# Loading the stacked parts and the maxima of the scores: five and one transfers for six and three

**Profile.** How to read it: one execution, slowest core, us unless ns; L and a number is a source line. 1 busy time by engine, 2 the same in 40 slices (tenths; PEclk the granted TensorE clock), 3 DMA queues, 4 the chain that set the end, 5 groups by cost and what they waited for, 6 DMA issues and landing times.

```text
span 431.1 us, 9594 instructions
## 1 busy us (share of the span) xinstructions
PE 361.5 (84%) x2688; PEld 266.4 (62%) x2688; DVE 295.2 (68%) x1075; ACT 260.8 (60%) x662; POOL 221.6 (51%) x316
## 2 busy tenths in 40 slices
PE   2785898898988899888887888238999999999785
PEld 2453555666656666555554455027998989888685
DVE  3458498999999999999989535704655655555222
ACT  2364478988888888888656642105566556555304
POOL 2133125366666866666755552501666676666700
PEclk9697599999999999999989999759999999999969
DMA  7446554654556554434730000333233323311178
GB/s 265 129 107 192 156 166 98 160 138 117 156 150 187 136 155 146 114 90 109 196 100 28 26 21 15 105 112 89 83 93 99 93 89 93 99 59 49 50 269 323
DMA packets 43226, 52.33 MB, mean 121 GB/s; under 512 B 8211, under 2 KB 35763, under 8 KB 43027
## 3 DMA queue, kind: packets, MB, share of 16 engines
q1 hardware_dynamic: 38214, 41.01, 33.6%
q0 software_dynamic: 4544, 9.38, 6.6%
q10 hardware_dynamic: 416, 1.33, 1.1%
HBM read 33.74 MB, written 19.76 MB: 124 GB/s over the span
## 4 chain that ended last, share of the span: by engine, by line
DVE 29%; PE 24%; ACT 19%; issue 13%; DMA 6%; SPq 3%; DVEq 2%; POOL 2%; ACTq 1%; POOLq 0%
DVE gT_both L1197 6%; DVE mneg L975 5%; PE PV L1264 4%; ACT rest L817 4%; DVE yb L1205 3%; ACT ys L826 3%; PE MX L1328 3%; DMA prob<-res 2%; ACT xT L810 2%; PE MX L1242 2%; PE W L1284 2%; PE W L1309 2%; PE W L1310 2%; ACT parts L664 2%; DVE st L982 2%
## 5 line engine op out<-in xcount | busy, mean ns | idle before, releaser
L975 DVE TENSOR_REDUCE mneg<-MX 128x2 f32<-128x512 f32 x128 | 83.6, 675 | 5.2 <-PE MX L1242 5.1
L615 ACT ACTIVATE prob<-EX 128x512 f32<-128x512 f32 x128 | 70.8, 598 | 11.0 <-PE EX L1252 9.5
L527 POOL DMA_INDIRECT slots<-rows,dest x64 | 63.3, 988 | 21.9 <-issue 15.1
L1242 PE MATMUL MX<-kst,qst 96*128 96x256 bf16 x256 | 50.4, 282 | 6.7 <-DMA kst<-qk_parts 3.4
L1252 PE MATMUL EX<-qst,kst 99*128 99x256 bf16 x256 | 46.4, 275 | 5.8 <-ACT prob L615 4.9
L1560 PE MATMUL W<-w2s,gT_both 128*128 x312 | 42.8, 280 | 3.1 <-DVE gT_both L1197 1.6
L1560 PEld LDWEIGHTS W<-w2s,gT_both 128*128 128x128 f32 x312 | 38.8, 191 | 9.4 <-issue 8.4
L601 POOL DMA_INDIRECT res<-ys,xt_more x36 | 35.3, 982 | 16.8 <-ACT ys L826 11.4
L1550 PE MATMUL EX<-xT,Ae_both 128*128 128x256 f32 x156 | 41.0, 386 | 0.0
L1189 DVE COPY Ae_both<-A 128x512 f32 x39 | 16.7, 429 | 32.9 <-PE PV L1550 19.7
L1252 PEld LDWEIGHTS EX<-qst,kst 99*128 99x128 bf16 x256 | 21.0, 98 | 23.6 <-ACT prob L615 18.1
(11 more groups left out here) (213 smaller groups left out, 831.8 us busy)
## 6 DMA issues: line engine op xcount, KB each, us to landing
qk_parts<-parts SPq DMA_DIRECT2D x16, 384.0 KB, 3.0
qst<-qk_parts SPq DMA_DIRECT2D x16, 192.0 KB
kst<-qk_parts SPq DMA_DIRECT2D x16, 192.0 KB
xt_more<-slots SPq DMA_DIRECT2D x18, 130.0 KB, 2.2
qst<-qk_parts SPq DMA_DIRECT2D x16, 128.0 KB
kst<-qk_parts SPq DMA_DIRECT2D x16, 128.0 KB
X<-res SPq DMA_DIRECT2D x4, 512.0 KB, 6.7
prob<-res SPq DMA_DIRECT2D x4, 512.0 KB, 7.5
```

The costliest lines, as they stand in the source:

```text
L527: pool.indirect_dma_start(out=slots, out_offset=bass.IndirectOffsetOnAxis(ap=dest[q][:, n, k:k + 1], axis=0), in_=rows[q][:, n, k, :], in_ ...
L615: act.activation(prob[:, h, :, :], EX[h % 2][:], ACT.Exp, scale=SCALE).then_inc(s["ex_ok"], 1)
L975: dve.tensor_reduce(mneg[p][:, 2 * pair:2 * pair + 2, k], MX[c % 2][:], AX.X, ALU.max, negate=True).then_inc(s["mx_ok"], 1)
L1242: mm = pe.matmul(MX[c % 2][:, u, :], stack(qst, b, h, k * P, P), stack(kst, b, h), start=True, stop=True)
```

**Timings so far.**

| what | value |
|---|---|
| time, median of 3 runs | 433.43 us (431.04 to 435.4) |
| the profiled execution: own time, span | 432.87 us, 431.1 us |
| busy over the span: PE, DVE, ACT, POOL | 84%, 68%, 60%, 51% |
| DVE busy, slices 8 to 18 of 40 | 90% or more in ten, 80% in one |
| 16 DMA engines' mean busy share, same slices | 40 to 60%, 70% in one |
| store of the parts, 384 KB, issue to landing | 3.0 us |
| row maxima, 128x512 to 128x2, x128 | 83.6 us, 675 ns each |
| exponentials, 128x512, x128 | 70.8 us, 598 ns each |
| packets of the main hardware queue | 38214, 41.01 MB |

**Reference program.**

```python
x = x + conv_attention(group_norm(x))          # per image
t = to_tokens(x)                               # 4096 tokens of 128
q, k, v = heads(ln(t) @ Wq.T), ...             # 8 heads of 16
attn = softmax(q @ k^T / 4)                    # per image and head: 256 x 256
t = t + (attn @ v) @ Wo.T
t = t + moe_top2_of_8(ln(t))                   # experts of width 256
```

**Change tried.** The three transfers of the maxima become one, with three rows as destination. The stacks are read by five transfers, of 64 and 32 rows (`qst`) and 32, 32 and 32 rows (`kst`), some of which read a part twice by a stride of zero; the order of the six pairs in the stack is another, the set of pairs is the same. A row is named as one run of 2048 elements where it was 8 runs of 256. The ring's index is a plain number, as in the unrolled loop it was already. The semaphore of the stacks is split in two by the parity of the image.

```diff
-LOADS = 6
+LOADS = 5
...
                     done(sp, s["mT_ok"], b + 1)
-                    for part in range(3):
-                        d = qst[STACK + part:STACK + part + 1, bass.ds(ring, 1), :]
-                        sp.dma_start(d.rearrange("p o (r t) -> p (o r) t", t=P),
-                                     mrow[q][part * H * TPB:(part + 1) * H * TPB, :]
-                                     ).then_inc(s["mrow_ld"], 16)
+                    sp.dma_start(qst[STACK:QROWS, ring, :].rearrange("a (r t) -> a r t", t=P), mrow[q][:]).then_inc(s["mrow_ld"], 16)
...
-                    src = scr[bass.ds(b, 1)].rearrange("o a (d h) t -> (o a d) h t", h=H)
-                    for dst, runs in ((qst, ((0, 3), (0, 2), (0, 1))), (kst, ((3, 6), (4, 6), (5, 6)))):
-                        row = 0
-                        for lo, hi in runs:
-                            n = (hi - lo) * HD
-                            sp.dma_start(dst[row:row + n, bass.ds(ring, 1), :].rearrange("p o (h t) -> p (o h) t", h=H),
-                                         src[lo * HD:hi * HD]).then_inc(s["stack_ld"], 16)
-                            row += n
+                    src = scr[b].rearrange("a (d h) t -> a d (h t)", h=H)
+                    half = 4 * HD
+
+                    def twice(v):
+                        return v.rearrange("(o a) d n -> o (a d) n", o=1).broadcast_to([2, v.shape[0] * HD, H * N])
+
+                    for dst, lo, hi, v in ((qst, 0, half, twice(src[0:2])), (qst, half, STACK, src[0:3:2]),
+                                           (kst, 0, half // 2, twice(src[4:5])), (kst, half // 2, half, twice(src[5:6])),
+                                           (kst, half, STACK, src[3:6:2])):
+                        sp.dma_start(dst[lo:hi, ring, :], v).then_inc(s[f"stack_ld{b % 2}"], 16)
...
-                    done(act, s["mrow_ld"], b - 1, 48)
+                    done(act, s["mrow_ld"], b - 1, 16)
...
-                    done(pe, s["stack_ld"], b + 1, 16 * LOADS)
+                    pe.wait_ge(s[f"stack_ld{b % 2}"], 16 * LOADS * (b // 2 + 1))
...
-                    done(pe, s["mrow_ld"], b + 1, 48)
+                    done(pe, s["mrow_ld"], b + 1, 16)
```

More of the change, by code:

```diff
@@ L358, in hybrid_block @@
             t1_mm T_ok bn1 agg1 nm1_ok ve1_ok rs1_ok nb1_ok tn1_ok t2_mm xnT_ok qk_mm hi_ok rest_ok
-            mid_ok lo_ok v_mm v_ok vaug_ok parts_st stack_ld mx_mm mx_ok mp0 mr0 mp1 mp2 mT_mm mT_ok
+            mid_ok lo_ok v_mm v_ok vaug_ok parts_st stack_ld0 stack_ld1 mx_mm mx_ok mp0 mr0 mp1 mp2 mT_mm mT_ok
             mrow_ld ex_mm ex_ok pv_mm oT_ok rden_ok onrm_ok ao_ok wo_mm t2_ok bn2 agg2 nm2_ok ve2_ok
```

**Predicted.** The prediction took VectorE to bound the kernel where the change acts, in a 13.03 us round without transfers. Gains of 0.6 + 0.3 + 0.4 = 1.3 us, less than the runs' scatter, gave 432.1 us, within 428.0 to 436.5 us.

**Outcome.** Slower: a run takes 40.2% more time than it did.

| | before | after |
|---|---|---|
| time, median of 10 runs each | 433.18 us | 607.56 us (604.44 to 613.45) |
| ratio, 95% interval | | 1.402 (1.396 to 1.408) |
| span of the profiled execution | 431.1 us | 605.6 us |
| mean granted clock of TensorE over the span | 0.945 | 0.807 |
| PE waiting for the stacks (`MX` waits for `kst`) | 3.4 us, 2 times | 144.6 us, 16 times |

`MX` is the product whose row maxima VectorE takes, the first that reads the stacks.

What follows compares the result with a forecast made beforehand.

Steps and rivals of the forecast that it cites:

- The change removes work from the SP queue alone; the bytes stay as they are.: SP queue: two of three maxima issues go, about 1.2 us an image, and one of six stack issues, 0.59 us.
- Larger pieces can only shorten the transfers a little.: Stack transfers at the start of the pipeline: pieces that land sooner give back perhaps 0.3 us.
- In the steady state nothing: the stacks are wanted some 8 us after the last issue, at 176.8.: Steady state: stack issues end at 168.89, the product reading them belongs to the next step, so fewer issues gain nothing.
- The strongest way to a slower time: a doubled outer dimension is spread over fewer engines, 508 us.: A 256 KB stack load on two DMA engines takes 16 us, 5 us late, about 15 images; over 1% slower: 0.12.
- The sum is 1.3 us.: TensorE's waits: for stacks at pipeline start, 0.6 us from one issue and 0.3 from earlier landing; for maxima 0.4 us.

**Why the prediction was wrong.**

I forecast 432.1 us (428.0 to 436.5) and no change; the kernel took 607.56 us, 1.402 times the time before.

**The main cause.** Each of the five new stack loads has a source with an outermost dimension of 2 (a part fetched twice by a stride of zero, or two parts that are not neighbours), and such a load is carried by two of the sixteen DMA engines. The profile after shows the DMA share at 0.13 to 0.14 (2 / 16 is 0.125) and 53 to 55 GB/s while TensorE waits for the stacks; the kernel before had 0.58 to 0.70 between 167 and 171 us, while its stacks were loaded. It was shown both ways. With the five loads cut into ten plain ones and all else of the change kept, the kernel took 433.62 us (ratio 0.9996, 0.9961 to 1.003). With an outermost 2 put into the six loads of the kernel before, by reading the rows of each part in another order and nothing twice, it took 598.56 us; with 4, 473.25; with 8, 436.02; with 16, 433.81. The last one (ratio 1.0017, 0.9996 to 1.0038) shows that what else this edit changes, the order and naming of the rows and a semaphore split in two, costs nothing that can be measured.

**"The change removes work from the SP queue alone; the bytes stay as they are."** This is the step that failed: it took the transfers' time as given by their bytes. The bytes did stay (52.33 and 52.32 MB), but the engines that carry the stacks went from sixteen to two, and TensorE's waits for the stacks from 3.4 to 144.6 us. The number of engines fits the count of packets in the profile, under one assumption: if each load leaves one small packet for every engine that it uses, the six stack loads and three of the maxima leave (6 + 3) x 16 = 144 an image, and the new ones 5 x 2 + 3 = 13, in all 131 x 16 = 2096 fewer. The count under 512 bytes went from 8211 to 6115, which is 2096. The same count gives, to the packet, the kernels with an outermost 2, 4, 8 and 16 (1344, 1152, 768 and 0 fewer), the one with the single load of the maxima alone (720 fewer, three engines for that load, whose destination has three rows) and the one with ten plain loads (304 more). The Trainium skill, "DMA: Bandwidth & Descriptors", section "Rules for kernel authors", warns of just this: an outermost dimension of size c below 16 confines a DMA to at most c engines, with a leading broadcast of c copies as its example. The runs agree with it, for the broadcast and for a dimension that is none.

**"Larger pieces can only shorten the transfers a little."** There were no larger pieces. Packets of 512 B to 2 KB number 35763 - 8211 = 27552 before and 33667 - 6115 = 27552 after, those of 2 to 8 KB 7264 in both. The same bytes went in packets of the same size classes, so naming a row as one run of 2048 elements in place of eight of 256 that lie end to end changed nothing.

**"In the steady state nothing: the stacks are wanted some 8 us after the last issue, at 176.8."** The spare time was real but smaller. The first product of the next image starts at 174.75 us, 5.9 us after the last issue at 168.89 and 9.42 us after the first at 165.33. The changed kernel needed 20.05 us from first issue to use. Of that, 14.6 us are 768 KB at the 54 GB/s of two engines, an estimate. The overrun of 10.6 us an image meets the 10.9 us that were lost, and it cannot be caught up: PE runs the late product ahead of the transposition of the maxima, and SyncE issues the next stacks only behind the load of those maxima, so a late image makes the next one's loads late by as much. The waits of TensorE for the stacks grew by 141.2 of the 174.4 us; the rest was not split up. The lower clock after each wait is in it, with 0.8 us in the one round that was read.

**"The strongest way to a slower time: a doubled outer dimension is spread over fewer engines, 508 us."** This mechanism was the right one, but I gave slower only 0.12, and 508 us is 75 us of loss where 174.4 were measured. I priced one load of 256 KB at 8 KB per us and engine, a rate taken from a store of 384 KB that landed in 3.0 us; in two of those (171 to 173 us) the sixteen engines were busy for only 0.51 of the time. Two engines moved 54 KB per us, 27 each, over three times that rate. Against that, all five loads went that way, 768 KB and not 256, one behind the other on the same two engines. The two errors nearly cancel, 16 us forecast and 14.6 by the measured rate, and that is luck. What made the loss larger is what the forecast left out: from first issue to use it took 20.05 us and not 16, the first use before the change was 2.05 us earlier than I had read it (174.75 for 176.8), and 16 images paid, not 15. The store of the parts landed late too, in 13.5 us for 3.0, but it is 2% of the chain that ended last.

**"The sum is 1.3 us."** The terms were too small to test singly, but with one load of the maxima for three and all else as before the kernel took 433.41 us (ratio 0.9988, 0.9957 to 1.002), and with ten stack loads for six no more than with six. The saving in the queue was 1.04 us an image, as one issue of three rows took 0.74 us and three took 1.78. In the steady state the SP queue was not on the path of these kernels, as forecast; in the changed kernel, whose loads are late, it came onto it with 9% of the chain that ended last, for 3% before.

**What to carry to other kernels.**

Before fewer transfers are traded for fewer issues, look at the outermost dimension of each side: here loads of 16 or more plain rows went over sixteen engines, loads with an outermost 2 over two, and one with three rows as destination over three, by the count of packets. The trace shows it in two places without any experiment: a DMA share stuck near k / 16 while only such loads on k engines run, and a number of packets under 512 bytes that falls by 16 - k a load. Spare time between issue and first use is to be read at the first instruction that reads the data, and where the next issue waits for something behind that instruction, an overrun is paid again in every round.

**What the runs showed of the hardware.**

- Two DMA engines carried 51 to 55 GB/s of rows of 4096 bytes, 25.5 to 27.5 GB/s each.
- A store issued behind loads on few engines lands late: the 384 KB store took 3.0 us to land, 3.5 with the stack loads on eight engines, 5.8 on four, and 13.1 to 13.5 on two. That its share on those few engines stands behind the loads fits this, but was not tested by itself.
- Four times the engines from 2 to 8 gave back 162.5 of 165 us, the last doubling to 16 another 2.2 (436.02 to 433.81): what counts is whether the loads fit into the 9.42 us between issue and use.
- With PE idle between 178 and 184 us the granted clock fell from 1.00 to 0.50 (2.4 to 1.2 GHz). After such a wait, at 0.50 as well, the two products on the stacks, the convolution's and the transposition of the maxima took 1.81 us (162.47 to 164.28) where at full clock they took 1.04 in the kernel before (174.75 to 175.79). That is 0.8 of the 10 us that a round lost.
